# Two attentions whose order of work is computed from a model of three engines at build time

## The edit

The plan is no longer put together from fixed positions and weights. There are three streams (scores, projections, maxima), each in its own fixed order, and a model with a clock for TensorE, VectorE and ScalarE. At each place in the list the stream is taken whose next unit would begin with the shortest wait; among equals the one with the largest share of its work left. A unit H may not come between the two halves of a unit J or V. The tail of the list and the units themselves are unchanged, as is the part of the list that runs before the first step.

```diff
--- before.py
+++ after.py
@@ -45,7 +45,6 @@
 SPLIT_PRODUCTS = ((0, 0), (0, 1), (1, 0))
 MASKED = -(2.0 ** 127)
-BEGIN = {True: 0, False: 8}
 SPREAD = 2
 Q_PARTS = (0, 0, 1)
 K_PARTS = (0, 1, 0)
@@ -201,47 +200,104 @@
-
-
-
     NJ = 8 if windowed else 4
     rounds = 4 if windowed else 8
     per_group = rounds // 4
-    units = 8 if windowed else 16
-    weight = {"Z": 0, "S": 4 if windowed else 2, "O": 5, "O1": 5, "H": 2, "T": 2, "J1": 4, "J": 4, "V1": 4, "V": 4}
+    upt = 8 if windowed else 16
+
+    pe = {"S": 0.9 if windowed else 0.5, "O1": 0.85 if windowed else 0.55, "O": 1.1 if windowed else 0.55,
+          "H": 0.65, "T": 0.65, "J1": 1.0, "J": 1.0, "V1": 0.8, "V": 0.8, "M": 0.75 if windowed else 0.4, "N": 0.3}
+    signal = 0.15
+
+    scores, values = [], []
+    for r in range(rounds):
+        for n in range(4):
+            if n == 2 and r:
+                scores.append(("O1", r - 1, 0))
+            if n == 3 and r % per_group == 1 % per_group and r > per_group:
+                scores.append(("H", (r - 1) // per_group - 1, 0))
+            scores.append(("S", 4 * r + n, 0))
+        if r:
+            scores.append(("O", r - 1, 0))
+    scores += [("O1", rounds - 1, 0)] + ([("H", 2, 0)] if windowed else []) + [("O", rounds - 1, 0), ("H", 3, 0)]
     project = [(k, n, 1) for n in range(2) for k in ("V1", "V")] + [("T", 0, 2), ("T", 1, 2)] \
         + [(k, j, 2) for j in range(NJ) for k in ("J1", "J")]
-    others = [("Z", 0, 2)]
-    for r in range(rounds):
-        for s in range(4):
-            if s == 2 and r:
-                others.append(("O1", r - 1, 0))
-            if s == 3 and r % per_group == 1 % per_group and r > per_group:
-                others.append(("H", (r - 1) // per_group - 1, 0))
-            others.append(("S", 4 * r + s, 0))
-
-            for _ in range(3 if windowed else 1):
-                if project and 4 * r + s >= (4 if windowed and project[0][2] == 2 else 1):
-                    others.append(project.pop(0))
-        if r:
-            others.append(("O", r - 1, 0))
-    others += [("O1", rounds - 1, 0)] + ([("H", 2, 0)] if windowed else []) + [("O", rounds - 1, 0), ("H", 3, 0)]
-    assert not project
     maxima = []
     for i in range(TPS):
-        for m in range(units):
-            maxima.append(("M", i * units + m, 1))
-            if i and m == units // 2:
+        for m in range(upt):
+            maxima.append(("M", i * upt + m, 1))
+            if i and m == upt // 2:
                 maxima.append(("N", i - 1, 1))
-    begin = BEGIN[windowed]
-    total = sum(weight[k] for k, _, _ in others) - begin
-    plan, done, taken = [], -begin, 0
-    for unit in others:
-        plan.append(unit)
-        done += weight[unit[0]]
-        want = len(maxima) * max(0, done) // total
-        plan += maxima[taken:want]
-        taken = want
+
+    streams = [scores, project, maxima]
+    works = [sum(pe[k] for k, _, _ in stream) for stream in streams]
+    left = list(works)
+    at = [0] * 3
+    t_pe, t_dve, t_act = 0.0, 1.4, 0.0
+    exp_done, banks01, bank7 = {}, [0.0, 0.0], 0.0
+    heads_done, zT_done, turned_at, neg_done, used = {}, 0.0, 7.0 if windowed else 1.6, 0.0, 0
+    plan = [("Z", 0, 2)]
+    while any(at[k] < len(streams[k]) for k in range(3)):
+        best = None
+        for k in range(3):
+            if at[k] == len(streams[k]):
+                continue
+            kind, n, _ = streams[k][at[k]]
+            ready = 0.0
+            if kind == "H" and at[1] and project[at[1] - 1][0] in ("J1", "V1"):
+                continue
+            if kind == "S":
+                ready = exp_done.get(n - 2, 0.0)
+            elif kind in ("O1", "O"):
+                ready = exp_done[4 * n + 3]
+            elif kind == "H":
+                ready = max(heads_done[n], bank7)
+            elif kind == "T":
+                ready = max(turned_at, bank7)
+            elif kind in ("J1", "V1"):
+                ready = max(bank7, zT_done)
+            elif kind == "M":
+                ready = max(banks01[used % 2], 10.0 if upt // 2 <= n < upt else 0.0)
+            elif kind == "N":
+                ready = max(banks01[used % 2], neg_done)
+            start = max(t_pe, ready)
+            key = (round(max(start - t_pe - 0.1, 0.0), 3), -left[k] / works[k])
+            if best is None or key < best[0]:
+                best = (key, k, start)
+        _, k, start = best
+        kind, n, d = streams[k][at[k]]
+        at[k] += 1
+        plan.append((kind, n, d))
+        left[k] -= pe[kind]
+        t_pe = start + pe[kind]
+        seen = t_pe + signal
+        if kind == "S":
+            t_act = max(t_act, seen) + 1.03
+            exp_done[n] = t_act + signal
+        elif kind == "O" and n % per_group == per_group - 1:
+            t_act = max(t_act, seen) + 0.6
+            heads_done[n // per_group] = t_act + signal
+        elif kind == "H":
+            t_dve = max(t_dve, seen) + 0.7
+            bank7 = t_dve + signal
+        elif kind in ("T", "V"):
+            t_act = max(t_act, seen) + 0.6
+            bank7 = t_act + signal
+            zT_done = bank7 if kind == "T" else zT_done
+        elif kind == "J":
+            first = 0.7 if windowed else 1.4
+            t_dve = max(t_dve, seen) + first
+            bank7 = t_dve + signal
+            if windowed and n % 2:
+                t_dve += 1.8
+        elif kind in ("M", "N"):
+            last = kind == "M" and n % upt == upt - 1
+            t_dve = max(t_dve, seen) + (0.3 if kind == "N" else 0.45 if windowed and n < upt else 0.72)
+            banks01[used % 2] = t_dve + signal
+            used += 1
+            if last:
+                t_dve += 0.6
+                neg_done = t_dve + signal
     return plan + [("G", 0, 0), ("N", TPS - 1, 1), ("G", 1, 0), ("W", 0, 0), ("W", 1, 0)]
```

## The computation

```python
def attention(x, wq, wk, wv, wo):            # A: 16 heads of 16
    q = (x @ wq).reshape(b, s, N_HEADS, HEAD_DIM)   # k, v likewise
    q = apply_rope(q, cos, sin); k = apply_rope(k, cos, sin)
    mask = (j <= i) & (i - j <= WINDOW_PER_SIDE)
    scores = jnp.einsum('bqhd,bkhd->bhqk', q, k) * scale
    scores = jnp.where(mask[None, None], scores, jnp.finfo(scores.dtype).min)
    probs = jax.nn.softmax(scores, axis=-1)
    out = jnp.einsum('bhqk,bkhd->bqhd', probs, v).reshape(b, s, -1)
    return out @ wo
...
def _L0_attn_b_ref(x, w_q, w_k, w_v, w_o):   # B: the same without rope and mask
    scores = jnp.einsum('bqhd,bkhd->bhqk', q, k) * scale
    weights = jax.nn.softmax(scores, axis=-1)
    out = jnp.einsum('bhqk,bkhd->bqhd', weights, v)
    return out.reshape(B, S, D_MODEL) @ w_o.T
...
x = x + _L0_attn_a_ref(_layernorm(x, axis=-1), ...)
x = x + _L0_ffn_ref(_layernorm(x, axis=-1), ...)
x = x + _L0_attn_b_ref(_layernorm(x, axis=-1), ...)
x = x + _L0_ffn_ref(_layernorm(x, axis=-1), ...)
```

## The kernel as it stood

| | us |
|---|---|
| median of 3 runs | 2874.67 |
| lowest, highest | 2848.8, 2877.1 |
| the profiled execution's own time | 2854.65 |
| its span in the profile | 2852.9 |
| TensorE (PE) busy | 2320.9 (81%) |
| VectorE (DVE) busy | 1528.1 (54%) |
| ScalarE (ACT) busy | 937.9 (33%) |
| GpSimd (POOL) busy | 665.0 (23%) |

### Its profile

The page is one execution under the profiler, slowest core; times in us unless marked ns, Lnnn a source line. Parts: engine busy times, 40 slices in busy tenths (PEclk is TensorE's granted clock), DMA queues, the critical chain, the costliest instruction groups (busy, mean ns, idle before and its releaser), DMA issues. The chain is left out here.

```text
span 2852.9 us, 35859 instructions
## 1 busy us (share of the span) xinstructions
PE 2320.9 (81%) x11872; PEld 1478.0 (52%) x11872; DVE 1528.1 (54%) x3206; ACT 937.9 (33%) x1256; POOL 665.0 (23%) x602
## 2 busy tenths in 40 slices
PE   0788999989878884799995478888889933599997
PEld 0234444445557673688884133333333333488886
DVE  7444555545355554455553567777676434455553
ACT  0012222223421110355552014454444711355543
POOL 2011000110024332344552200000000026354543
PEclk9879999999988997899997659999997965799999
DMA  4534442243032101234324533332332051243422
GB/s 133 96 60 69 76 73 53 50 61 66 2 135 45 45 27 28 79 74 104 69 27 92 103 50 75 76 69 57 75 67 31 2 150 30 58 104 69 104 30 27
DMA packets 132644, 188.31 MB, mean 66 GB/s; under 512 B 36846, under 2 KB 82318, under 8 KB 128272
## 3 DMA queue, kind: packets, MB, share of 16 engines
q1 hardware_dynamic: 101776, 156.45, 24.2%
q0 software_dynamic: 30720, 29.99, 7.1%
HBM read 120.50 MB, written 69.60 MB: 67 GB/s over the span
## 5 line engine op out<-in xcount | busy, mean ns | idle before, releaser
L571 DVE TENSOR_REDUCE b_row_max<-banks 128x1 f32<-128x512 f32 x512 | 334.6, 687 | 123.9 <-PE banks L683 110.5
L492 ACT ACTIVATE b_probs<-banks 128x1024 f32<-128x1024 f32 x256 | 254.4, 1025 | 297.3 <-PE banks L719 296.0
L568 DVE TENSOR_REDUCE a_row_max<-banks 128x2 f32<-128x512 f32 (+1 forms) x256 | 157.6, 623 | 236.9 <-PE banks L677 232.7
L492 ACT ACTIVATE a_probs<-banks 128x1024 f32<-128x1024 f32 x128 | 130.1, 1024 | 360.7 <-PE banks L712 360.6
L683 PE MATMUL banks<-b_k_stack,b_q_stack 48*128 48x512 f32 x512 | 224.7, 543 | 26.8 <-DVE b_row_max L571 26.5
L683 PEld LDWEIGHTS banks<-b_k_stack,b_q_stack 48*128 48x128 f32 x512 | 86.7, 201 | 248.7 <-DVE b_row_max L571 220.8
L1299 PE MATMUL banks<-n_rowsT,n_fc_parts 128*128 128x512 f32 x768 | 182.8, 394 | 2.1 <-DVE n_rowsT L1199 2.1
L1299 PE MATMUL banks<-m_rowsT,m_fc_parts 128*128 128x512 f32 x768 | 182.3, 393 | 2.1 <-DVE m_rowsT L1199 2.1
L646 PE MATMUL banks<-a_zT,a_wqk 128*128 128x512 f32 x256 | 152.9, 692 | 31.7 <-DVE a_rows L537 20.3
L1314 PE MATMUL banks<-n_hid_parts,n_fc_parts 128*128 128x512 f32 x768 | 178.3, 391 | 0.0
L1314 PE MATMUL banks<-m_hid_parts,m_fc_parts 128*128 128x512 f32 x768 | 178.2, 391 | 0.0
(11 more groups left out here) (234 smaller groups left out, 4003.0 us busy)
## 6 DMA issues: line engine op xcount, KB each, us to landing
qk_parts<-a_parts SPq DMA_DIRECT2D x32, 512.0 KB, 2.8
m_fc<-in_fc SPq DMA_DIRECT2D x16, 1024.0 KB, 7.6
qk_parts<-b_parts SPq DMA_DIRECT2D x32, 512.0 KB, 2.8
n_fc<-in_fc SPq DMA_DIRECT2D x16, 1024.0 KB, 7.2
a_q_stack<-qk_parts SPq DMA_DIRECT2D x96, 128.0 KB, 5.6
a_k_stack<-qk_parts SPq DMA_DIRECT2D x96, 128.0 KB, 8.5
b_q_stack<-qk_parts SPq DMA_DIRECT2D x96, 128.0 KB, 4.4
b_k_stack<-qk_parts SPq DMA_DIRECT2D x96, 128.0 KB, 7.0
```

Of the source, the lines that this page charges most:

```text
L492: act.activation(probs[:, r % 2, s, :], psum[:, 2 + 2 * (n % 2):4 + 2 * (n % 2), :].rearrange("p a c -> p (a c)"), ACT.Exp, scale=SCALE).t ...
L568: ins = dve.tensor_reduce(row_max[:, i, h:h + 3:2], scores, AX.X, ALU.max)
L571: ins = dve.tensor_reduce(row_max[:, i, h:h + 1], psum[:, k % 2, :], AX.X, ALU.max)
```

## Forecast, written ahead of the run

TensorE was taken to set the pace in the steady part of both attentions, so only its idle time could be won. From 2862 us, minus 47 us of waits, plus 6 us for late reloads: 2821 us, range 2780 to 2866.

## Timing with the edit

The edit cost 4.6% of the run time.

The changed kernel takes 2984.78 us, median of 4 runs (2975.91 to 2988.57), against 2861.74 us for the kernel before (2841.86 to 2877.1): a ratio of 1.0456, 95% interval 1.0402 to 1.051. It is 123 us slower. The ratios in this document are taken with their intervals from fast runs alone and are not the quotients of the medians (here 1.043), which lie inside the intervals.

A forecast was written before the change was run, and what follows sets the result against it.

The forecast's parts named there:

- The waits at the end of each sequence: TensorE's waits for heads, output and the maxima's transfer: fixed by the tail of the plan, so no change counted.
- The lateness of the projections and of the reload behind them: Steady steps of both attentions: stack reload queued behind later projections, mostly covered by slack; 0.5 us for 12 steps, 6 us.
- The strongest way to the slow side: Each of 12 steps: first maxima wait about 7 us for the reload, 84 us, giving 2899 us; slower by over 1%: 0.11.
- 60% of 78.2 us, 47 us: TensorE in both attentions: share of its waits between units removed by swapping in units that can begin.
- The four waits: TensorE: row maxima 26.5 us, projection split 23.6 (full attention), rope reads 20.3 and 7.8 (windowed); 78.2 us in all.

## Review

### Why the prediction was wrong

The forecast was 2821 us (2780 to 2866), a gain from swapping waiting units for ready ones. Measured were 2984.78 us, 123 us more than before, slower by 4.56% (4.02 to 5.1).

The main cause is the late end of the projections. With one number in the tie-break that lets the projection stream run ahead again, the rest of the model kept, the kernel took 2838.12 us, 147 us less. With the old plan and only its projections spread over the step it took 3023.91 us. Late projections push the reload of the first half of the stacks directly in front of the transfer of the maxima, which the next score unit needs. In attention B the second half's reload begins ahead of it too, 24 transfers of 128 KB in 12 us; in attention A it is the 12 of the first half, and the second half's follow 2 us behind. The maxima, four transfers of 16 KB, land after 8.8 and 12.0 us instead of 3.9 and 3.6. TensorE's waits for them rose from 22.5 to 89.6 us. With that idle time the granted clock fell from 0.90 to 0.863, and the same matmuls took 68.1 us longer. A quarter of the bytes in the first half's reload brought 85 us back; holding the second half until the maxima were in brought 58 us; both together brought 93 us, and the 39 us that then remain to the kernel before are not divided among causes.

Point by point:

- "The waits at the end of each sequence (heads, output, the maxima's transfer) are fixed by the tail of the plan and stay." This is the step that failed. The tail's list of units is the same, but the length of one of its waits is set by what else is in the DMA engines, and the change moved exactly that. These waits were put at no change and grew by 67.1 us, about as much as the whole rise of TensorE's idle time (65.8 us). The waits for the heads did not stay either (last point).
- The lateness of the projections and of the reload behind them was seen as a cost, and priced at 0.5 us for each of 12 steps, 6 us. The price looked only at whether the stacks arrive in time for the row maxima. They do: the waits for key stacks are 4.0 us after, 3.7 us before. The queue's other customers were not looked at: the maxima's transfer, and the instruction packets for which VectorE appears to wait at the turn of the loop (up to 11.7 us instead of 2.8; this was not tested by itself).
- The strongest way to the slow side named the right event, a late reload, and the wrong victim: the first maxima waiting for the reload, 7 us a step, 2899 us. The wait was indeed up to 8.5 us a step, but at the first score unit, for the maxima.
- The clock had no term in the sum. It doubled the loss: 65.8 us more idle, 68.1 us more busy. With 12 extra matmuls a step in the place of the idle time, the other lines took 50.2 us less and the clock was 0.884, but the kernel's time, 2976.88 us, hardly changed, as the extra work took 96.7 us. The second low stretch, at 1892 us, lies ahead of any such wait and was not isolated.
- "I count 60% of 78.2 us, 47 us" of removed waits. The four waits (TensorE for the row maxima, the projection split and the rope reads) fell to 50.3 us, by 27.9 us, and the waits at H and G on VectorE rose by 30.8 us, from 13.2 to 44.0. All idle time of TensorE other than the maxima's transfer changed by 1.3 us: nothing was won. And 9.7 of the 78.2 us could not be won: the longest wait for the rope reads, a single one, stands at 73.5 us, ahead of the first step, in a part of the list that the change leaves alone, and it is there in the changed kernel as well (9.7 us at 74.3 us). The projections that now run late share bank 7 with H (17.1 us), and in the windowed plan the maxima are used up, so that H2, O3, H3 and G0 follow each other with nothing between (15.7 and 6.6 us). Even with the projections early, the row-maxima waits were 44.0 us against 26.5 before and the four waits together 72.5 us, 5.7 less than before, while the waits for the maxima's transfer, now landing in 2 us, fell by 12.2 us. So the gain of that kernel over the one before, 0.7%, does not show the forecast swap of waiting units at work.

### What to carry to other kernels

When a schedule is recomputed from a model, list what the model has no clock for, here the DMA queues, and find for each moved unit which transfers it releases and which small, urgent transfer they will meet. A stream with slack in its own consumer can still be urgent, because finishing early is what keeps its traffic away from the critical hand-over; balancing all streams to end together put their traffic at the same moment here. An idle stretch of TensorE at a step's end should be priced together with the clock behind it, here about as much again; putting other work in its place won nothing net.

### What the runs showed of the hardware

A 16 KB transfer issued by GpSimd landed in 2.0 us with the engines free, and in 12.0 us (at most 13.0) amid 24 transfers of 128 KB that the SyncE queue issued within 12 us around it; with 12 directly in front and none behind, it took 8.1 us. A queue of its own did not keep it from waiting. The Trainium skill, "DMA: Bandwidth & Descriptors", section "Issuing engines are not separate DMA queues", says that transfers started by different engines run on the same 16 DMA engines and interleave. The traces agree on the sharing (102.0% and 6.3% of the 16 engines in the same 11 us).

VectorE stood still for 2.8 us at the turn of the loop with one packet on each instruction queue and nothing else in the DMA engines, and for up to 11.7 us when the reloads were in the engines beside those packets. That it waits for its own instructions is the likely reading of these rows; it was not tested alone.
